# Row statistics of the attention projection: squares summed on ScalarE in place of bn_stats and bn_aggr on VectorE

### Which function is being tuned?

```python
# FAVOR attention: 16 heads of width 8, 64 features
qkv = layernorm(x) @ qkv_w.T + qkv_b
comb = dn @ proj.T - 0.5 * |dn|^2              # dn = q or k / sqrt(8)
feat = exp(comb - max(comb)) / 8 + 1e-6        # of q and of k
out  = feat_q @ (feat_k.T @ v) / (feat_q @ sum(feat_k) + 1e-6)
x1   = x + layernorm(out @ proj_w.T + proj_b)  # the statistics that are changed
# feed-forward with five spiking steps
y    = relu(layernorm(x1) @ W_fc.T) ** 2 @ W_proj.T
n    = spikes in 5 steps of (0.9 * mem + y - reset)
out  = x1 + layernorm(n / 5)
```

### What was edited?

The two `bn_stats` and two `bn_aggr` of each batch leave VectorE. ScalarE instead squares the projection, tile by tile, and sums each row with `accum_out`; it does so between the exponential of the second half of q and the copy of kv. GpSimd makes the variance from the sum (times 1/128, plus epsilon), in one instruction as before. The squares themselves go to a buffer that nothing reads.

```diff
             @batch
             def rstd_proj(b):
+                p = b % 2
                 wait(pool, s_x1, 2 * upto(b - 1))
-                power(1, b, EPS_LN, neg_half)
+                pool.wait_ge(s_square, 2 * (b + 1))
+                wait(pool, s_rstd[1], b)
+                pool.tensor_scalar(var[1][:, :], square_sum[p][:, :], 1.0 / D, EPS_LN, ALU.mult,
+                                   ALU.add).then_inc(s_var[1], 1)
+                pool.wait_ge(s_var[1], b + 1)
+                pool.tensor_tensor(rstd[1][p][:, :], var[1][:, :], neg_half[:, :], ALU.pow).then_inc(s_rstd[1], 1)
...
+            @batch
+            def squares_proj(b):
+                act.wait_ge(s_proj, b + 1)
+                wait(act, s_var[1], upto(b - 1))
+                wait(act, s_square, 2 * b)
+                for t in range(NT):
+                    act.activation(squares[:, t, :], one_bank(PROJ, b)[:, t * D:(t + 1) * D], ACT.Square,
+                                   accum_out=square_sum[b % 2][:, t:t + 1]).then_inc(s_square, 1)
+
             for t in range(STEPS):
                 exp_q(t - 4, 1)
+                squares_proj(t - 5)
                 copy_kv(t - 4)
...
-            @batch
-            def stats_proj(b):
-                dve.wait_ge(s_proj, b + 1)
-                stats(1, b, [one_bank(PROJ, b)[:, t * D:(t + 1) * D] for t in range(NT)])
...
             for t in range(STEPS):
-                stats_proj(t - 5)
                 max_k(t - 3, 1)
```

More of the change, by code:

```diff
@@ L202, in sandwich_kernel @@
         nmean = sb("nmean", [P, NT])
+        square_sum = two("square_sum", [P, NT])
+        squares = sb("squares", [P, NT, D])
         xmean = sb("xmean", [P, NT])
@@ L285, in sandwich_kernel @@
         s_xo = sem("s_xo")
+        s_square = sem("s_square")
         s_store = sems("s_store")
```

### Where does the old version spend its time?

How to read it: one execution, slowest core, us unless ns; L and a number is a source line. 1 busy time by engine, 2 the same in 40 slices (tenths; PEclk the granted TensorE clock), 3 DMA queues, 4 the chain that set the end, 5 groups by cost and what they waited for, 6 DMA issues and landing times. The chain is left out here.

```text
span 249.9 us, 7544 instructions
## 1 busy us (share of the span) xinstructions
PE 223.0 (89%) x2519; PEld 162.6 (65%) x2521; DVE 194.7 (78%) x574; ACT 176.6 (71%) x344; POOL 141.9 (57%) x435
## 2 busy tenths in 40 slices
PE   8878779899999999999999999999999999977440
PEld 3444345578787868786877687777777766666330
DVE  3219675969599999999998999898998989663940
ACT  1452676687979797978888887979797776873400
POOL 6022523445356767675757575757576675727464
PEclk9999997999999999999999999999999999999975
DMA  5344132131312131414141414141413210000010
GB/s 165 133 128 139 53 87 65 48 103 58 94 60 91 55 117 50 126 42 130 42 129 42 131 45 130 42 129 42 129 58 96 76 34 21 3 22 24 0 42 21
DMA packets 24167, 18.75 MB, mean 75 GB/s; under 512 B 3137, under 2 KB 23746, under 8 KB 24130
## 3 DMA queue, kind: packets, MB, share of 16 engines
q1 hardware_dynamic: 23842, 17.29, 22.6%
q10 hardware_dynamic: 288, 0.98, 1.1%
HBM read 11.97 MB, written 6.29 MB: 73 GB/s over the span
## 5 line engine op out<-in xcount | busy, mean ns | idle before, releaser
L399 POOL TENSOR_SCALAR var<-mv 128x2 f32<-128x2 f32 x64 | 14.0, 218 | 67.1 <-issue 42.7
L998 DVE TENSOR_REDUCE nmax_q<-wide 128x16 f32<-128x1024 f32 x32 | 39.0, 1221 | 12.2 <-PE wide L702 11.9
L998 DVE TENSOR_REDUCE nmax_k<-wide 128x16 f32<-128x1024 f32 x32 | 37.7, 1220 | 3.6 <-PE wide L702 2.8
L401 POOL TENSOR_TENSOR rstd<-var,neg_half 128x2 f32<-128x2 f32 x48 | 34.0, 708 | 4.0
L883 PE MATMUL wide<-cst,hsq 128*128 128x128 f32 x256 | 33.0, 284 | 2.3 <-ACT hsq L607 2.2
L883 PEld LDWEIGHTS wide<-cst,hsq 128*128 128x128 f32 x256 | 31.9, 198 | 4.7 <-ACT hsq L607 4.1
L556 ACT ACTIVATE eq_t<-wide 128x1024 f32<-128x1024 f32 x32 | 30.8, 1014 | 3.7 <-PE wide L758 3.6
L871 PE MATMUL wide<-x_t,wfc_t 128*128 128x256 f32 x128 | 31.4, 388 | 1.1 <-ACT x_t L595 1.0
L564 ACT ACTIVATE ek<-wide 128x1024 f32<-128x1024 f32 x32 | 31.0, 1021 | 0.7 <-PE wide L781 0.7
L871 PEld LDWEIGHTS wide<-x_t,wfc_t 128*128 128x128 f32 x128 | 23.0, 189 | 10.2 <-ACT x_t L595 7.7
L1076 DVE SCALAR_TENSOR_TENSOR cnt<-y_sb,cnt 128x256 f32<-128x256 f32 x64 | 27.7, 433 | 2.2
(11 more groups left out here) (108 smaller groups left out, 472.8 us busy)
## 6 DMA issues: line engine op xcount, KB each, us to landing
stack<-parts_dram SPq DMA_DIRECT2D x128, 64.0 KB, 2.3
xin<-in_x_dram SPq DMA_DIRECT2D x16, 128.0 KB, 2.4
parts_dram<-hi SPq DMA_DIRECT2D x16, 128.0 KB, 1.9
parts_dram<-lo SPq DMA_DIRECT2D x16, 128.0 KB, 1.9
out_dram<-xo SPq DMA_DIRECT2D x16, 128.0 KB, 1.9
cst<-in_rest_dram ACTq DMA_DIRECT2D x1, 704.0 KB, 4.6
cst<-in_front_dram SPq DMA_DIRECT2D x1, 320.0 KB, 3.0
ind<-in_indicator_dram ACTq DMA_DIRECT2D x1, 256.0 KB, 4.8
```

The lines of the kernel that those rows point to most:

```text
L401: pool.tensor_tensor(rstd[k][p][:, :], var[k][:, :], exponent[:, :], ALU.pow).then_inc(s_rstd[k], 1)
L998: dve.tensor_reduce(nm[:, t, :], w.rearrange("p (h m) -> p h m", h=H), AX_X, ALU.max, negate=True).then_inc(s_done[t], 1)
```

### How fast was the old version?

| what | before |
|---|---|
| median of 3 runs | 252.36 us (252.09 to 252.9) |
| the profiled execution | 251.8 us, span 249.9 us |
| PE (TensorE matmul) busy | 223.0 us (89%) |
| DVE (VectorE) busy | 194.7 us (78%) |
| ACT (ScalarE) busy | 176.6 us (71%) |
| POOL (GpSimd) busy | 141.9 us (57%) |

### Did it help?

Slower: a run takes 1.1% more time than it did.

| what | before | after |
|---|---|---|
| median | 252.23 us (249.78 to 253.28, 6 runs) | 255.06 us (253.34 to 255.85, 6 runs) |
| ratio to before | | 1.0111, 95% interval 1.0065 to 1.0156 |
| profiled execution, span | 251.8 us, 249.9 us | 255.06 us, 253.1 us |
| VectorE / ScalarE busy | 194.7 / 176.6 us | 184.0 / 182.2 us |

The change makes the kernel 1.1% slower, by 2.8 us and not by the 9 us that were forecast. VectorE was relieved of 10.7 us and ScalarE's busy time grew by only 5.6 us, since neighbouring instructions of ScalarE overlap in the trace, and more so when they follow each other without a gap.

A forecast was written before the change was run, and what follows sets the result against it. It took a ring of hand-overs through ScalarE, repeating every 12.68 us, as the bound: squares of 0.65 to 1.0 us less about 0.26 us of gaps, likeliest 0.56 us a batch, 9 us in all; 261.4 us, range 256.5 to 266 us.

The forecast's parts named there:

- the 9 us that were forecast: Whole kernel: the delay of the high parts over the 16 batches, 6 to 12 us, likeliest 9 us in all.
- VectorE's removed work counts for nothing: VectorE before the maxima of the keys: it still waits 0.37 us for TensorE's k features, so removing 7.8 us of bn_stats buys nothing.
- The route by which the time was to fall to 248 us: VectorE's whole work sets the period: 0.8 us less a batch, a third counting, gives about 248 us; faster had chance 0.07.
- The length of the pair: ScalarE, in front of the copy of kv: two squares with accumulated sums and accumulator reading take 0.65 to 1.0 us.
- The slack: ScalarE from the copy of kv to the high parts: only about 0.26 us of gaps, 0.19 us right before the high parts.
- The sum: Per batch: high parts end 0.4 to 0.75 us later, likeliest 0.56 us, and VectorE passes the whole delay on.
- 16 longer steps: Whole kernel: the delay, likeliest 0.56 us a batch, is counted in all 16 batches.
- GpSimd: GpSimd's rstd: comes about 1 us later, at some 135.5 us, still before the residual wants it.

### Why was the prediction wrong in size and right in direction?

**The main cause.** The change costs 2.8 us because two squares with sums occupy ScalarE for 0.50 us in each step, in front of the copy of kv. TensorE had about 0.35 us to spare before it needed that copy; the other 0.14 us makes each step longer, 12.82 us in place of 12.68 us. In the profiles the eleven steps from batch 4 to batch 15 cost 1.6 us more. A further 1.1 us is lost at the end. The remaining 0.5 us between the two profiles lies at the start, about half of it ahead of the first squares. VectorE's relief gives nothing back: with its statistics put back beside the squares the kernel took 254.5 us against 255.06 us, with a step of 12.82 us both times.

**VectorE's removed work counts for nothing: right.** The prediction said that VectorE waits for TensorE's k features behind the statistics anyway. With the statistics gone and no squares put in, the kernel took 252.33 us, a ratio of 0.9992 (0.9957 to 1.0027). The route by which the time was to fall to 248 us is closed by this.

**The length of the pair: too long. This is the step that failed most.** The prediction took 0.65 to 1.0 us for the two squares and their sums, and 0.50 us is measured. It started from two scalings of 372 ns that were said to follow each other in 0.32 us. That is half of the 0.63 us from the start of the first to the end of the second; by their starts the second follows 0.26 us after the first, and the pair holds the queue for 0.54 us, from 125.71 us to the next instruction at 126.25 us:

```profile
125.71 0.63 ACT L616 ACTIVATE y_sb<-wide,rstd 128x128 f32<-128x128 f32 x2
126.25 0.38 ACT L595 ACTIVATE x_t<-wide 128x256 f32<-128x256 f32 x1
```

On top of this the prediction added time for the accumulator, and a square with its read turned out to hold the queue no longer than a scaling. One square has a mean of 280 ns and the read of its accumulator one of 212 ns, but these overlap: from the start of a square to that of its read it takes 0.16 us, and from there to the next instruction's start 0.09 us. The Trainium skill, "ScalarE: Activation LUTs", section "What ACT_TABLE_LOAD costs", says that ACTIVATEs in a row overlap by about 93 ns, and gives 186 ns + 0.833 ns per element with immediate scale and bias, which makes an estimated 293 ns for 128 elements. In this trace the squares took 280 ns, 13 ns less, and a scaling of 373 ns overlaps the next by about 0.11 us. For a scale by pointer the Trainium skill gives 93 ns more in the same place, 386 ns by estimate. The scalings with such a scale took 373 ns. So the scalings that the prediction took as its model were the longer form.

**The slack: in the wrong place and a little too small.** The prediction said that the delay reaches the high parts through ScalarE's own queue, less 0.26 us of gaps there. What counted was TensorE's out product, which follows other work of TensorE and needed the copy of kv only later. Three doses show it, against the 12.68 us before. With one square a step (0.25 us) the step was 12.68 us; with two (0.50 us) 12.82 us; with four (1.00 us) 13.33 us. Nothing is lost up to about 0.35 us, and everything beyond. With the same pair of squares behind the copy of kv in place of in front of it, the step was 12.68 us: ScalarE's own queue had just room for the pair, and the loss in the changed kernel runs through TensorE.

**The sum.** With the measured terms it is 0.50 - 0.36 = 0.14 us a step in place of the prediction's 0.56 us. Of the 0.42 us between them, about 0.32 us is the length of the pair (0.82 us in the middle of its range) and 0.10 us the slack. The prediction also counted 16 longer steps, where the timeline has twelve, from batch 3 to batch 15, that together took 1.8 us more. So the steps gave 1.8 us and not 9 us. With 0.50 us for the pair the prediction's own sum would have given 0.24 us a batch and 3.8 us in all. That it would have come near the measured 2.8 us is in part luck, since it has no loss at the end and too many longer steps.

**The end: missed.** The prediction said nothing of the last steps. There the projection that is squared isn't long complete, but just being made, and the squares of the hidden layer of batch 14 stand behind it in ScalarE's queue, so TensorE waits 1.66 us before the product of batch 14 (0.10 us if they stand ahead). With this one order exchanged in the last step alone, the start of the very last product came 1.3 us earlier behind the last high parts, with the step unchanged at 12.82 us, and the kernel took 253.59 us in place of 255.06 us.

**GpSimd: right that it does no harm, wrong in size.** The prediction had rstd, the factor that normalises the projection, come 1 us later, and in the same sentence at 135.5 us, which is only 0.7 us behind the 134.80 us before. Counted from the end of the exponentials it came 0.11 us later (1.54 us before, 1.65 us after), since before the change GpSimd was busy with its output addition until 133.70 us, longer than VectorE needed for the statistics; the residual starts 1.33 us behind it. With the squares behind the copy of kv, rstd came later still, 1.93 us behind the exponentials, and the step was 12.68 us: so it is not GpSimd that makes the step longer.

**What stays open.** With the pair behind the copy of kv the step is as short as before, and yet two of four executions took 255.0 us and two 258.4 us; the one that was profiled, of 258.39 us, spent 64.4 us in the end and not 60.5 us, with TensorE at the lower clock. The placement is not needed for that: one of ten executions with VectorE's statistics put back took 259.07 us at a granted clock of 0.952, and two of ten with one square a step 257.7 and 258.1 us at 0.946. Whether the placement makes it more frequent four executions can't tell, and why the other two took 255.0 us, as the changed kernel did, although the longer steps had cost it 1.6 us, is not shown.

### What carries over to other kernels?

Before work is moved to an engine with idle time, look for the one consumer that will want the next result of that engine, and measure how long it would have gone without it: the move is free up to that slack and counts in full beyond it, whatever the engine's busy share says. Put such work behind the instruction for which another engine waits, not in front. In a software pipeline, read the last steps apart from the others, because an operand that is long complete in the middle may be the last thing to arrive at the end, and everything queued behind its reader then waits too.

### What did the runs show of the hardware?

- An ACTIVATE with an accumulated sum is two entries of the trace, 280 ns and 212 ns, and occupies the queue for 0.25 us at this size (128x128 from PSUM), since the entries overlap.
- TensorE's granted clock fell to half in the end of some executions and not in others with the same waits. Before the product of batch 14 TensorE waited 1.17 us and then 1.66 us both in the changed kernel and in the one with the squares behind the copy of kv; the product took 2.05 us at a granted clock of 1.00 in the first and 3.78 us at 0.50 in the second, that is at 2.4 and 1.2 GHz. The Trainium skill, "TensorE: Matmul & The Clock Gate", Part 1, gives the clock gate two states, 1.2 and 2.4 GHz, and none between. The 1.00 and 0.50 of these stretches agree.
- This matters as much as the change: three groups of products at half clock cost 5.2 us, nearly twice the 2.8 us that was looked for. Executions of 257.7 us and more, at granted clocks of 0.945 to 0.952, came five times in 30 in the four kernels whose profile shows TensorE waiting 1.40 or 1.66 us before the product of batch 14, and not once in 58 in the three kernels where it doesn't wait there, whose lowest granted clock was 0.962. This suggests that the longer wait makes the fall more likely, but doesn't show it: where the order in the last step alone took the wait away, there was no such execution in ten, nor in the six with the wait.
